# Dense attention on x itself with centred keys, the first combine row by DMA, and other steps moved, in a four-layer kernel on one core

### Which function is being tuned?

```python
def _L3_xattn_ref(key, value):
    scale = 1.0 / jnp.sqrt(jnp.asarray(d, dtype=key.dtype))
    att_weights = jnp.einsum('btd,bsd->bts', key, value) * scale
    att_probs = jax.nn.softmax(att_weights, axis=-1)
    return jnp.einsum('bts,bsd->btd', att_probs, value)
...
x = x + jnp.tanh(g_ffn[0]) * _L0_ffn_ref(_layernorm(x, axis=-1), ...)   # 8 experts, top 2
...
x = x + jnp.tanh(g_ffn[2]) * _L2_ffn_ref(_layernorm(x, axis=-1), ...)   # 16 experts, each takes its top 32 tokens
x = x + jnp.tanh(g_xattn[3]) * _L3_xattn_ref(_layernorm(x, axis=-1), ctx_1024)
x = x + jnp.tanh(g_ffn[3]) * _L3_ffn_ref(_layernorm(x, axis=-1), ...)   # RMS norm, 8 experts, top 2, clipped SwiGLU
```

### What was edited?

- Dense attention: x itself is transposed and multiplied with keys less their mean over features, which two matmuls with I - 1/128 make during the last chosen experts. The scores less their maximum are multiplied by the inverse root. Statistics of x are taken between these steps; keep-warm matmuls change in number.
- In the first and the last FFN the first combine row comes by DMA as the others do, the transposed combine weights one step earlier; ScalarE splits the third expert's weights one step earlier.
- The value matmuls write only the heads that their half of the partitions needs.
- The first three key blocks of the second attention are built ahead of its start.
- In the last FFN POOL splits the last weights ahead of adding the normed x.

```diff
@@ -150,6 +151,7 @@
     c[:, L_IOTA:L_IOTA + TOP_C] = np.arange(1, TOP_C + 1)
+    c[:, L_CENTRE:L_CENTRE + P] = np.eye(P) - 1.0 / D
     return c
...
@@ -333,6 +337,7 @@
         r1 = qT
+        ctxT_centred = qT
         rp = sb("rp", [P, 2, S])
...
@@ -473,7 +481,7 @@
         def value_source(b, p2):
-            return bank[b][p2 * S:(p2 + 1) * S, :].rearrange("p (n i j c) -> p n i j c", i=2, j=2, c=DK)[:, :, p2, :, :]
+            return bank[b][p2 * S:(p2 + 1) * S, 0:HALF // 2].rearrange("p (n j c) -> p n j c", j=2, c=DK)
...
@@ -566,6 +574,8 @@
                 sp.wait_ge(comb_stored, 16 * (f + 1))
+                if f != 1:
+                    spread(0, 0)
                 spread(1, 1)
...
@@ -615,12 +625,17 @@
-                keep_warm(((20, 0), (17, 7))[n == 7][half], 2 if n == 7 else 0)
-                if n < 7:
-                    pe.wait_ge(out_added, (2, 4)[n == 6])
-                pe.wait_ge(xn_ready, NT * n + 4 * half + 4)
+                if n == 6:
+                    keep_warm((5, 0)[half], 2)
+                    pe.wait_ge(out_added, 3 + half)
+                else:
+                    keep_warm(((20, 0), (17, 7))[n == 7][half], 2 if n == 7 else 0)
+                    if n == 2:
+                        pe.wait_ge(out_added, 2)
+                    pe.wait_ge(xn_ready, NT * (n - (n == 7)) + 4 * half + 4)
                 for i in range(4):
-                    last = nc.tensor.transpose(bank[6 + half][:, i * P:(i + 1) * P], src[:, 4 * half + i, :], ident)
+                    dst = bank[(4 if n == 6 else 6) + half][:, i * P:(i + 1) * P]
+                    last = nc.tensor.transpose(dst, src[:, 4 * half + i, :], ident)
                 last.then_inc(xT_psum, 4)
...
@@ -656,8 +671,9 @@
                         b = 4 * g + i
-                        for rows in (slice(0, S), slice(S, P)):
-                            last = mm(bank[banks[n % 2]][rows, i * P:(i + 1) * P], src[:, b * S:(b + 1) * S], w)
+                        for p2 in range(2):
+                            heads = w.rearrange("p (n i c) -> p n i c", i=2, c=2 * DK)[:, :, p2, :]
+                            last = mm(bank[banks[n % 2]][p2 * S:(p2 + 1) * S, i * S:(i + 1) * S], src[:, b * S:(b + 1) * S], heads)
                     last.then_inc(v_psum, 1)
...
@@ -719,7 +735,8 @@
                         keep_warm((6, 3)[g - begin - 1], 3 if m == 2 and g - begin == 1 else 6)
-                    pe.wait_ge(blocks_ready, 2 * g + 2)
+                    pe.wait_ge(keys_ready, g + 1)
+                    pe.wait_ge(blocks_ready, g + 1)
                     after(pe, raw_ready, 2 * g)
...
@@ -848,23 +865,15 @@
-            def first_row(f):
-
-
-                if f == 1:
-                    pe.wait_ge(rsel_ready, 1)
-                else:
-                    pe.wait_ge(comb_ready, (1, 0, 4)[f])
+            def first_row():
+
+
+                pe.wait_ge(rsel_ready, 1)
                 for half in range(2):
-                    if half == 1 and f != 1:
-                        pe.wait_ge(tiles_ready, (1, 0, 2)[f])
                     for i in range(4):
                         t = 4 * half + i
-                        dst = bank[6 + half][:, i * P:(i + 1) * P]
-                        if f == 1:
-                            last = mm(dst, const[:, C_ID + t:C_ID + t + 1].broadcast_to([P, P]), rsel[:, :, :])
-                        else:
-                            last = mm(dst, comb[:, 0, t:t + 1].broadcast_to([P, P]), ident)
+                        last = mm(bank[6 + half][:, i * P:(i + 1) * P], const[:, C_ID + t:C_ID + t + 1].broadcast_to([P, P]),
+                                  rsel[:, :, :])
                     last.then_inc(row_psum, 1)
...
@@ -955,7 +964,10 @@
-                    pe.wait_ge(row_ready, 2 * f + 2)
+                    if f == 1:
+                        pe.wait_ge(row_ready, 2)
+                    else:
+                        pe.wait_ge(tiles_ready, (1, 0, 2)[f])
                     if f == 2:
...
@@ -1104,11 +1116,21 @@
+            def centred_context():
+
+
+                pe.wait_ge(s_product_ready, 2 * SPARSE - 1)
+                for half in range(2):
+                    mm(bank[half][:, :], late[:, L_CENTRE:L_CENTRE + P], ctxT[:, half * HALF:(half + 1) * HALF])\
+                        .then_inc(centred_psum, 1)
+
             def chosen_experts():
...
                         chosen_up(2 * i, 0)
+                    if i == TWOS:
+                        centred_context()
                     if i > 0:
...
@@ -1148,9 +1170,8 @@
                     values(wT[:, 7, :], ctxT, (0, 1))
-                if n == 3:
+                if n == 2:
                     combine_tiles(1)
-                    first_row(0)
                 if n == 6:
...
@@ -1231,17 +1252,19 @@
             for half in range(2):
-                transposes_of_x(6, x_norm, half)
+                transposes_of_x(6, x_tok, half)
                 keep_warm(3, 2)
                 pe.wait_ge(xT_ready, NT * 6 + 4 * half + 4)
+                if half == 0:
+                    pe.wait_ge(centred_ready, 2)
                 for i in range(4):
...
                         b = slice((8 * half + 2 * i + p2) * S, (8 * half + 2 * i + p2 + 1) * S)
-                        last = mm(bank[half][p2 * S:(p2 + 1) * S, i * S:(i + 1) * S], xT[:, b], ctxT[:, b])
+                        last = mm(bank[half][p2 * S:(p2 + 1) * S, i * S:(i + 1) * S], xT[:, b], ctxT_centred[:, b])
                         if i == 3:
...
             for g in range(2):
-                keep_warm(1 + g, 3 - g)
+                keep_warm(9 - 3 * g, 3 - g)
                 pe.wait_ge(p3_ready, g + 1)
...
@@ -1267,9 +1290,8 @@
                     pe.wait_ge(logits_read, 4)
-                if n == 3:
+                if n == 2:
                     combine_tiles(3)
-                    first_row(2)
                 if n == 4:
...
@@ -1448,9 +1470,9 @@
                         if first:
-                            if j == 3 * chunks:
+                            between(j)
+                            if j == 3 * chunks - (f != 1):
                                 split_up(f, 1, 0)
-                            between(j)
                         elif ej == SPLIT_UP_AT[f] and not (last and slot):
...
@@ -1503,9 +1525,8 @@
             def rows_0(j):
-                if j == 3:
+                if j == 2:
                     tiles_copied(1)
-                    row_halves(0)
             ffn(0, states[0], rows_0)
...
@@ -1575,6 +1596,10 @@
             for i in range(TWOS + 1):
+                if i == TWOS:
+                    for half in range(2):
+                        act.wait_ge(centred_psum, half + 1)
+                        act.copy(ctxT_centred[:, half * HALF:(half + 1) * HALF], bank[half][:, :]).then_inc(centred_ready, 1)
                 if i < TWOS:
...
@@ -1598,7 +1623,6 @@
             act.activation(stat_junk[:, 0:1], eps_col[:, :], ACT.Exp)
-            first_half_normed(6, x_norm, rstd)
             xT_halves(6)
...
@@ -1614,7 +1638,6 @@
                     tiles_copied(2)
-                    row_halves(2)
                 if j == 4:
...
@@ -1659,6 +1682,23 @@
+            def key_block(m, t, g):
+
+                after(pool, shifted_psum, 4 * (g - 2))
+                k_src = (kT[:, 0, :], kT[:, 1, :], kT[:, 0, :], ctxT)[m]
+                pool.tensor_tensor(k_blk[:, g % 3, :, :].rearrange("p b (i k) -> p b i k", i=QUAD),
+                                   k_src[:, t * P:(t + 1) * P].rearrange("p (b k) -> p b k", b=2).unsqueeze(2)
+                                   .broadcast_to([P, 2, QUAD, S]),
+                                   const[:, C_PM:C_PM + QUAD].unsqueeze(1).unsqueeze(3).broadcast_to([P, 2, QUAD, S]),
+                                   ALU.mult).then_inc(keys_ready, 1)
+
+            def first_keys():
+
+
+                pool.wait_ge(k1_ready, 2)
+                for t in range(3):
+                    key_block(1, t, NT + t)
+
             def mha(*calls, while_draining=None):
...
@@ -1667,14 +1707,11 @@
                         pool.wait_ge(proj_ready, (8, 10, 14)[m])
+                    if m != 1 or t > 2:
+                        key_block(m, t, g)
                     after(pool, shifted_psum, 4 * (g - 2))
-                    q_src, k_src = ((qT, kT[:, 0, :]), (qT, kT[:, 1, :]), (qT, kT[:, 0, :]), (xT, ctxT))[m]
+                    q_src = (qT, qT, qT, xT)[m]
                     cols = slice(t * P, (t + 1) * P)
-                    pool.tensor_tensor(k_blk[:, n, :, :].rearrange("p b (i k) -> p b i k", i=QUAD),
-                                       k_src[:, cols].rearrange("p (b k) -> p b k", b=2).unsqueeze(2)
-                                       .broadcast_to([P, 2, QUAD, S]),
-                                       const[:, C_PM:C_PM + QUAD].unsqueeze(1).unsqueeze(3).broadcast_to([P, 2, QUAD, S]),
-                                       ALU.mult).then_inc(blocks_ready, 1)
                     if g == 0:
...
```

(83 more changed lines are left out.)

### What did one profiled run look like?

The page is one execution under the profiler, slowest core; times in us unless marked ns, Lnnn a source line. Parts: engine busy times, 40 slices in busy tenths (PEclk is TensorE's granted clock), DMA queues, the critical chain, the costliest instruction groups (busy, mean ns, idle before and its releaser), DMA issues.

```text
span 501.9 us, 14537 instructions
## 1 busy us (share of the span) xinstructions
PE 465.1 (93%) x5976; PEld 350.5 (70%) x5991; DVE 326.6 (65%) x756; ACT 232.2 (46%) x537; POOL 164.5 (33%) x263
## 2 busy tenths in 40 slices
PE   8999899998998999999878999999997888999976
PEld 3667567884775466777646877877875456898966
DVE  6887456664674888888527855544532675787855
ACT  1436653303456322767655334444433356556531
POOL 4446511315463403888520212222211210211920
PEclk9999999999999999999889999999999999999989
DMA  8990005430000000000100212211102101043211
GB/s 283 325 169 5 23 1 161 138 117 19 5 3 3 2 0 3 4 5 3 44 1 1 89 38 65 65 56 50 46 24 86 42 2 44 24 142 121 69 38 54
DMA packets 29186, 29.71 MB, mean 59 GB/s; under 512 B 2224, under 2 KB 25280, under 8 KB 29120
## 3 DMA queue, kind: packets, MB, share of 16 engines
q1 hardware_dynamic: 27952, 27.18, 18.6%
q10 hardware_dynamic: 1168, 1.60, 1.0%
HBM read 28.17 MB, written 0.59 MB: 57 GB/s over the span
## 4 chain that ended last, share of the span: by engine, by line
PE 73%; POOL 7%; issue 7%; DVE 6%; ACT 5%; DMA 0%; POOLq 0%; ACTq 0%; DVEq 0%
PE psum L614 70%; POOL w_up_lo L1724 1%; POOL rstd_slot L1710 1%; POOL x_tok L1756 1%; PE psum L751 1%; DVE stats L1857 1%; PE psum L1089 1%; DVE x_norm L1867 1%; PE psum L623 1%; POOL shift_slot L1712 1%; POOL x_tok L1695 1%; DVE x_tok L2068 1%; DMA w_dn<-in_L_ffn_down_proj 0%; PE psum L831 0%; ACT act_out L1445 0%
## 5 line engine op out<-in xcount | busy, mean ns | idle before, releaser
L1724 POOL TENSOR_TENSOR w_up_lo<-w_up,w_up_hi 128x512 fp32r<-128x512 f32 (+1 forms) x32 | 38.7, 1212 | 201.9 <-ACT w_up_hi L1399 126.3
L614 PEld LDWEIGHTS psum<-w_dn,hid 128*32 128x32 f32 (+1 forms) x1344 | 80.3, 138 | 12.2 <-issue 7.1
L614 PE MATMUL psum<-w_dn,hid 128*32 128x128 f32 (+1 forms) x1344 | 85.5, 276 | 3.1 <-issue 1.8
L614 PE MATMUL psum<-xT_hi,w_up_lo 128*128 128x512 f32 x136 | 60.5, 445 | 7.5 <-POOL w_up_lo L1724 3.2
L1879 DVE TENSOR_REDUCE raw_max<-psum 128x8 f32<-128x512 f32 x64 | 41.2, 686 | 21.1 <-PE psum L614 20.9
L614 PE MATMUL psum<-xT_lo,w_up_hi 128*128 128x512 f32 x136 | 54.1, 398 | 0.0
L614 PE MATMUL psum<-xT_hi,w_up_hi 128*128 128x512 f32 x136 | 54.0, 397 | 0.0
L1376 ACT ACTIVATE probsT<-psum 128x1024 f32<-128x1024 f32 x32 | 32.8, 1025 | 43.4 <-PE psum L614 43.3
L2140 DVE TENSOR_TENSOR hid<-act_out,psum 128x512 f32<-128x512 f32 x28 | 19.3, 688 | 37.2 <-ACT act_out L1548 37.1
L1673 POOL TENSOR_TENSOR k_blk<-kT,const 128x512 f32<-128x512 f32 x24 | 25.0, 1041 | 50.1 <-PE psum L614 38.2
L614 PE MATMUL psum<-zero_bf 128*128 128x512 bf16 x140 | 37.8, 405 | 1.7 <-POOL zero_bf L1632 0.9
(11 more groups left out here) (234 smaller groups left out, 963.2 us busy)
## 6 DMA issues: line engine op xcount, KB each, us to landing
comb_row<-combine SPq DMA_DIRECT2D x15, 512.0 KB, 4.2
v_blk<-in_value_zeros SPq DMA_DIRECT2D x2, 2048.0 KB, 17.8
w_up<-in_L_ffn_w SPq DMA_DIRECT2D x32, 128.0 KB, 2.3
w_dn<-in_L_ffn_w SPq DMA_DIRECT2D x16, 128.0 KB, 2.2
w_up<-in_L_ffn_mlp_w SPq DMA_DIRECT2D x8, 256.0 KB, 2.7
hid<-in_ctx SPq DMA_DIRECT2D x2, 512.0 KB, 15.9
w_up<-in_L_ffn_gate_up_proj SPq DMA_DIRECT2D x8, 128.0 KB, 2.6
w_dn<-in_L_ffn_mlp_w SPq DMA_DIRECT2D x8, 128.0 KB, 2.2
```

What stands on the lines that cost most here:

```text
L614: return nc.tensor.matmul(o, l, r, start=start, stop=stop)
L1724: pool.tensor_tensor(w_up_lo[:, slot, 0:m], w_up[:, slot, 0:m], w_up_hi[:, slot, 0:m].bitcast(F32), ALU.subtract).then_inc(w_lo_ready[f], 1)
```

### How long did it take before?

| | |
|---|---|
| median of 3 runs | 503.69 us (501.24 to 507.57) |
| profiled execution, own time | 503.73 us |
| its span | 501.9 us |
| TensorE busy | 465.1 us, 93% of the span |
| VectorE busy | 326.6 us, 65% |
| ScalarE busy | 232.2 us, 46% |
| POOL busy | 164.5 us, 33% |
| mean granted TensorE clock | 0.989 |

### What happened to the run time?

The kernel now needs 3.1% less time.

The changed kernel takes 488.93 us (median of four runs, 485.90 to 490.59) against 503.99 us for the kernel before (a fourth run of 504.29 us has joined its three); the ratio is 0.969, with a 95% interval of 0.9612 to 0.9768. That is 15.1 us less.

What follows compares the result with a forecast made beforehand. The prediction took a chain of small steps to set the dense attention's time, and TensorE waits elsewhere. Its terms, 3.0 + 3.4 + 1.7 + 1.6 + 3.5 + 0.3 = 13.5 us, led from 503.7 to 490.2 us, range 486 to 496.5.

Steps and rivals of the forecast that it cites:

- The dense attention: Dense attention stage: transposing x as soon as it is added takes nearly 5 us off ahead of the transposes; counted 3 us.
- nine keep-warm matmuls ahead of the transposed probabilities: Dense attention: some 1.9 us of these hold TensorE longer than the exponential does, so 3 us counted, not nearly 5.
- The centring matmuls for nothing: Last chosen experts: the two centring matmuls fall into an idle stretch and cost nothing.
- The first row in the last FFN: Last FFN: 16 row matmuls of 1.95 us disappear, and the next up product's wait for ScalarE; 3.4 us.
- The first row in the first FFN: First FFN: row matmuls disappear, but the gain is smaller since the DMA broadcast may land late; 1.7 us.
- The late broadcast: First and last FFN: combine row arrives after VectorE needs it, TensorE loses its clock; 507 us, slower by over 2% 0.02.
- The value matmuls: Half the columns written: two groups from 1.97 to about 1.35 us, four pairs and some in the opening; 1.6 us.
- The last weight split: Last FFN: with POOL's order turned, TensorE's 2.77 us idle wait and the slower matmuls behind it go; 3.5 us.
- the slower matmuls: Last FFN, right behind TensorE's wait for the last split: they go with the wait, within the 3.5 us.
- The keys built early: Second attention's early key blocks: 0.3 us, as keep-warm matmuls fill that time.

### Why was the prediction right, and which of its terms were off?

The change took 15.1 us off (503.99 to 488.93 us), where 13.5 us were forecast, from 503.7 to 490.2 us. The main cause is two moves of small jobs, the first combine rows taken off TensorE and ScalarE and the last weight split run first on POOL, 9.6 us in the traces; it is not the rewritten dense attention that gives the change its name. Four parts were put back in the changed kernel, one at a time. By the lengths of the stages that they touch they are worth 5.1 us (the first combine rows by matmul and ScalarE's order of work: 3.15, 1.4 and 0.5 us in three FFNs), 4.5 us (growing x on POOL ahead of the last weight split), 2.9 us (the dense attention) and 2.7 us (value matmuls on all columns), together 15.2 us. The first two, which take 16 small matmuls and their copies out of each of two FFNs and turn the order of two jobs on POOL, make nearly two thirds.

The medians of these runs lie 5.6, 4.5, 2.5 and 2.4 us above the changed kernel's. That their sum, 15.0 us, is so near to 15.1 is in part luck. Each rests on four or five runs, the runs of the changed kernel spread over 4.7 us, and the kernel before had medians of 502.45 and 502.23 us beside these runs instead of 503.99. The two smaller differences would not stand on medians alone; the stages in the traces carry them. Two checks at one clock agree: at a mean clock of 1.000 the span was 484.1 us for the changed kernel, 489.1 us with the first rows put back, and 487.1 us with the wide value matmuls.

The dense attention alone, put into the kernel before, gave 502.16 us, a ratio of 0.9969 (0.9936 to 1.0002), no difference that can be measured, though its stage was 2.9 us shorter. Six of its ten runs had mean clocks of 0.982 to 0.986, where the kernel before had a median of 0.992; among runs at 0.992 the gain was there (497.1 to 498.0 us of span against 500.3 and 500.4). Whether the new dense attention brings the lower clocks is open.

Step by step:

- **The dense attention, 3.0 us forecast.** From the first addition to x to the last logits the stage went from 22.15 to 19.26 us, 2.89 us, and with the old form put back it was 22.15 us again. The forecast had the head right: transposes began 1.0 us behind the addition to x instead of 5.6. It let nearly 5 us won there shrink to 3, and its reason was only half right. It blamed nine keep-warm matmuls ahead of the transposed probabilities, which hold TensorE for 1.9 us. With one and two such matmuls instead of nine and six the stage became 18.39 us, 0.87 us less; VectorE then stood at the root of the second half, which POOL delivers 0.48 us too late, and at one more multiply for each half. The matmuls were counted for too much and these steps for nothing; the two cancelled, and the size came out right by luck.
- **The centring matmuls for nothing.** Right: the two matmuls that take the mean off the keys took 1.88 us at 372.13 to 374.01, where TensorE had been idle for 1.57 us ahead of the down matmuls, and the addition to x came no later for it: the lead over the kernel before is 7.36 us at the start of the chosen experts and 7.25 us at their end.
- **The first row in the last FFN, 3.4 us forecast.** Measured 3.19 us, and 3.15 us when it was put back (54.45 us against 51.30). The traces fit the mechanism that was forecast: the matmuls took 1.95 us, and behind them TensorE had waited 1.94 us for ScalarE, which had waited for the matmuls in its turn; that wait is now 0.55 us. ScalarE's order of work was put back in the same run, so its share is not shown.
- **The first row in the first FFN, 1.7 us forecast.** Putting it back cost 1.4 us, with a scatter of some 0.5 us, since the same stage took 42.56 to 43.38 us in traces that share its code. The late broadcast that was named as the way to be slower did happen, with a wait of 0.65 us on VectorE, and the stage still became 2.2 us shorter (45.01 to 42.83 us, together with the value matmuls). What the forecast left out is ScalarE's new order in the middle FFN, where the copy of the selected rows now runs ahead of a weight split: putting it back with the rest made the stage of that FFN 0.5 us longer (202.64 against 202.12 us, both at full clock).
- **The value matmuls, 1.6 us forecast.** Under-sized: with the full width put back the first FFN took 1.2 us more and the stage ahead of the third attention 1.5 us, 2.7 us together, and 2.4 us by the medians. Two groups of value matmuls fell from 1.97 to 1.15 us, not to the 1.35 us that was assumed. The forecast's own numbers did not give its term either: four such pairs at 1.97 less 1.35 us are 2.5 us, and it counted 1.6 without a reason. In the opening, where some gain was forecast, there was none: the kernel after is 0.3 us later at the first up product, at 66.06 us, and was there at 66.04 us with the full width.
- **The last weight split, 3.5 us forecast.** Growing x on POOL, which nothing was waiting for, used to hold up the last split, which TensorE was waiting for. That was seen rightly, but the gain was under-sized, with the value matmuls the largest miss in a term: 4.47 us in the traces (37.36 to 32.89 us), 4.5 us when undone. Up to the first matmul on the last split weights 3.0 us went, of which TensorE's wait is 2.8 us; behind it 1.5 us went (21.88 us to the end before, 20.41 us after), and that is the clock.

  Behind the wait the granted clock was 0.78 over 7.9 us, in the kernel before, with the old order on POOL alone put back, and with the dense attention alone changed, three traces out of three that have this wait; in the changed kernel, and in it with the first rows, the dense attention, the keep-warm counts or the value matmuls put back, TensorE does not wait there, the clock does not fall, and the stage took 32.86 to 32.92 us. In the slow part matmuls of 512 columns started 0.43 us apart instead of 0.23, at a granted clock of 0.50, the lower of its two levels, 1.2 GHz instead of 2.4; the first group of up and down matmuls took 3.86 us instead of 2.29. The forecast had seen the slower matmuls and counted 0.7 us for them.

  The Trainium skill, TensorE: Matmul & The Clock Gate, in its section "HAM oscillation — how this bites in real kernels", describes a matmul kernel in which each wait for a DMA, of some 3 to 5 us, sends TensorE back to the low clock, so that every wait is paid a second time behind it. The traces agree in that order of events, with a single and shorter wait of 2.76 us and 1.5 us behind it. The same page gives 426.7 and 215.7 ns as the distance of back-to-back matmuls of 512 columns at either level, in its section "Wait — 56ns, not 53.3ns?". The traces show 0.43 us, which agrees, and 0.23 us, which is a little longer.
- **The keys built early, 0.3 us forecast.** From the first addition to x in the first FFN to the first exponential of the second router the traces show 0.26 us less (53.58 to 53.32 us). No run put them back alone, but with the full value matmuls put back the whole stage took 71.18 us against 71.44 in the kernel before, which leaves the same 0.26 us.

The remaining difference between the two profiled spans, 17.8 us against 15.1 in the medians, is no part of the change. In the profile of before the granted clock fell twice more, in the last attentions and ahead of the chosen experts, and cost about 3.0 us there (the time by which the changed kernel is ahead grows from 3.9 to 5.2 us between 245 and 252 us, and from 5.2 to 6.85 us between 257 and 263 us). The changed kernel's profile has no such fall:

```profile
242.00:252.00 10.00, 7.70 (x162) 5.79 (x156) 4.45 (x10) 6.84 (x24) 6.76 (x14) 0.83 0.20 57
```

```profile
242.00:252.00 10.00, 7.81 (x121) 4.28 (x111) 3.68 (x7) 6.94 (x25) 5.95 (x15) 1.00 0.09 29
```

These are the windows of the kernel before and of the changed one; the third number from the end, ahead of the DMA share, is the clock. With the old order on POOL, and with the dense attention as before, falls in this part came back although nothing there was changed, and the changed kernel's other three runs have mean clocks of 0.990 to 0.993. TensorE's longest wait there is 1.7 us in the trace of before and 1.7 us in the changed kernel's, which has no fall. So where they fall varies from run to run, and they are not counted for the change.

### What carries over to other kernels?

When a change rewrites one stage and moves a few small jobs besides, cost the small jobs first: a helper engine that does a long job ahead of the short one that TensorE waits for cost 4.5 us here, more than a whole stage of attention could give. Look for TensorE's longest single waits in the trace and follow each to what its releaser was doing; a wait of near 3 us is worth more than its length if slower matmuls stand behind it. And when a step is taken off the head of a chain, ask what the next engine in line is still waiting for: of 4.5 us won ahead of the transposes, 2.9 us arrived at the end. Before calling a few microseconds a gain or a loss, compare runs at the same mean clock, or the lengths of stages in the traces: one part that shortened its stage by 2.9 us did not show in the median of ten runs.

### What did the runs show of the hardware?

The clock fell to its lower level behind a wait of 2.75 to 2.77 us of TensorE, in three traces of three, and stayed there for some 3.5 us. In other places it fell in some executions and not in others with the same instructions and no wait over 1.7 us ahead, so a long wait is not the only thing that brings it down; what else does was not found: spans of the changed kernel were 484.1 us at a mean clock of 1.000 and 488.8 us at 0.990, so that one per cent of clock was worth 4.7 us.

Some products on VectorE took 2.5 times as long while POOL worked beside them. With the old order on POOL:

```profile
468.31 1.69 POOL L1759 TENSOR_TENSOR w_up_lo<-w_up,w_up_hi 128x512 fp32r<-128x512 f32 x1
468.80 1.74 DVE L2061 SCALAR_TENSOR_TENSOR hid<-act_out,lin 128x512 f32<-128x512 f32 x1
```

The same product takes 0.69 us elsewhere in this trace. In the last FFN of all eight traces, the six products of this kind that overlap a weight split are slow, and no other of them is. The one above ends 0.62 us behind the end of the split, nearly its own usual length. That the two hinder each other was not tested by a run.
